# Operands of two cross attentions made beside router, preparation and self-attention of the first batch

## What was changed

`context_operands` is gone. Keys and values are made in the router's block, on PE between the router's own products (`keys_values`), evicted by ACT from three banks of their own. The operands become work of the first region, ordered by its list scheduler: CA and CC (A1 and its row), CW (VW1), CV (V0T), VP, VB, KB and SPL (layouts and the split of the row), one batch after another, each stored from the one buffer of the later stages (STA, STK, STV, STW, STC). Weights and intermediates lie in buffers that stand idle then: wk1, wv1, and later V0A, V0B and V1, in the upper eight heads of QS, v1 and kv0 in those of KS, K1 in prob, probT and hid, wq1 and wo1 in wf1 and wf2. The rows KEEP_ROW and below of the upper heads are filled (FILL) once the last batch's operands are made, and only then are these heads stacked. The maxima of groups 0 and 1 now wait for the stacks of the lower eight heads alone, those of groups 2 and 3 for the upper. The scheduler places a product of the ring by what its eviction waits for too, in every region.

```diff
     def maxima(g, *after):
...
-            needs = [("sp", "STACK", hf, x) for hf in range(1 if i < 4 else 2) for x in range(4) if g == 0]
+            needs = [("sp", "STACK", hf, 2 * x + g // 2) for hf in range(1 if i < 4 else 2) for x in range(2)] + [("sp", "KEEP", g // 2, 0)]
...
+    if not post:
+        for u in range(B):
+            for x in range(2 * BANKS):
+                op("pe", "CA", u, x, 0.53, ("pe", "CA", u, x - 1))
+                op("act", "CA", u, x, 0.31, ("pe", "CA", u, x), ("sp", "STA", u - 1, 0))
+            for c in range(BANKS):
+                op("pe", "CC", u, c, 0.53, ("pe", "CC", u, c - 1))
+                op("dve", "CC", u, c, 0.38, ("pe", "CC", u, c), ("dve", "SPL", u - 1, 0))
+            op("dve", "SPL", u, 0, 5.3, *each("dve", "CC", u, BANKS), ("sp", "STC", u - 1, 0))
+            op("dve", "KB", u, 0, 1.4, ("sp", "STK", u - 1, 0))
+            op("dve", "VB", u, 0, 1.4, *each("pe", "CV", u - 1, NCH))
+            for x in range(8):
+                op("act", "VP", u, x, 0.9, *each("pe", "CW", u - 1, NCH))
+            for c in range(NCH):
+                n = sum(cc == c for cc, _ in SPANS) + (c == NCH - 1)
+                op("pe", "CW", u, c, 0.43 * n, ("pe", "CW", u, c - 1), *each("act", "VP", u, 8))
+                op("act", "CW", u, c, 0.27, ("pe", "CW", u, c), ("sp", "STW", u - 1, 0))
+                op("pe", "CV", u, c, 0.22, ("pe", "CV", u, c - 1), ("dve", "VB", u, 0))
+                op("dve", "CV", u, c, 0.2, ("pe", "CV", u, c), ("sp", "STV", u - 1, 0))
+            for name, needs, lands in (("STA", each("act", "CA", u, 2 * BANKS), 8.0), ("STK", [("dve", "KB", u, 0)], 4.0),
+                                       ("STV", each("dve", "CV", u, NCH), 4.0), ("STW", each("act", "CW", u, NCH), 8.0),
+                                       ("STC", [("dve", "SPL", u, 0)], 2.0)):
+                op("sp", name, u, 0, 0.45, *needs, lands=lands)
+        op("pool", "FILL", 1, 0, 4.5, *[k for k in ops if k[:3] in (("dve", "VB", B - 1), ("act", "VP", B - 1), ("dve", "KB", B - 1))])
+        op("pool", "FILL", 0, 0, 4.5, *[k for k in ops if k[:3] in (("pe", "CV", B - 1), ("pe", "CW", B - 1))])
...
-            op("sp", "STACK", hf, i, 2.55, ("sp", "SPILL", hf, i), lands=5.2)
+            above = [("pool", "FILL", i // 2, 0)] if i % 2 else []
+            op("sp", "STACK", hf, i, 2.55, ("sp", "SPILL", hf, i), *above, lands=5.2)
...
         if in_ring(k):
+            d = drain(k)
+            for a in ops[d][2]:
+                if a in end and a != k:
+                    at = max(at, end[a] + landing(a, d[0]) - ops[k][0] - LAND["pe"])
...
-        context_operands(nc, a, scr, early, early_in)
...
+        Q_above, K_above = (x[:, 8:, :].rearrange("p h n -> p (h n)").bitcast(F32) for x in (QS, KS))
+        wk1, wv1 = (Q_above[:, x * KD * D1:(x + 1) * KD * D1].rearrange("p (k n) -> p k n", k=KD) for x in range(2))
+        v1 = K_above[:, 0:F1 * B * M].rearrange("p (f b m) -> p f b m", f=F1, b=B)
...
+                keys_values(0, 4)
...
+                keys_values(4, 6)
...
+                keys_values(6, 8)
...
+                keys_values(8, len(KV))
...
-        pool.memset(QS[KEEP_ROW:P, :, :].bitcast(F32), 0.0).then_inc(zeroed, 1)
...
+                pool.memset(QS[KEEP_ROW:P, 0:8, :].bitcast(F32), 0.0).then_inc(r_made, 1)
...
+                pool.memset(KS[KEEP_ROW:P, 0:8, :].bitcast(F32), ONE_PAIR).then_inc(r_made, 1)
...
-                        dve.memset(KS[KEEP_ROW:P, :, :].bitcast(F32), ONE_PAIR).then_inc(zeroed, 1)
...
+                        elif s == "CW":
+                            pe.wait_ge(wo1_in, 16)
+                            pe.wait_ge(v1_made, len(V1_PIECES) * (t + 1))
+                            o, ready = take(pe, s, t, i)
+                            pairs = [(V1[:, x, :], wo1[:, f, :]) for x, (c, f) in enumerate(SPANS) if c == i]
```

More of the change, by code:

```diff
@@ L55, with v1_pieces @@
 PARTS = 3
+SPANS = [(c, f) for c in range(NCH) for f in range(F1) if f * 2 * M < (c + 1) * P and (f + 1) * 2 * M > c * P]
+def v1_pieces():
+    pieces = []
+    for n, (c, f) in enumerate(SPANS):
+        for i in range(2):
+            lo, hi = max(c * P, (2 * f + i) * M), min((c + 1) * P, (2 * f + i + 1) * M)
+            if lo < hi:
+                pieces.append((n, f, i, lo - c * P, hi - c * P, lo - (2 * f + i) * M))
+    return pieces
+V1_PIECES = v1_pieces()
 Q_SLOTS = (0, 1, 0, 0, 1, 2)
@@ L166, in maxima @@
         op("sp", "ROWS", g, 0, 2.2, ("act", "ROWS", g, 0), lands=2.0)
+    if not post:
[23 more added lines that the diff above has]
+        op("pool", "FILL", 0, 0, 4.5, *[k for k in ops if k[:3] in (("pe", "CV", B - 1), ("pe", "CW", B - 1))])
+        op("sp", "KEEP", 0, 0, 1.8, lands=3.0)
+        op("sp", "KEEP", 1, 0, 0.9, ("pool", "FILL", 0, 0), ("pool", "FILL", 1, 0), lands=3.0)
+        op("sp", "LDF", 0, 0, 0.9, *[k for k in ops if k[:3] in (("pe", "CA", B - 1), ("pe", "CW", B - 1))])
+        op("sp", "LDS", 0, 0, 1.4, ("dve", "SPL", B - 1, 0))
+        for t in range(TT):
+            op("sp", "LDX", t, 0, 0.45, ("sp", "KEEP", 1, 0))
     if post:
@@ L661, in layers @@
         mask_rows, mask_cols = sb("mask_rows", [P, S], BF16), sb("mask_cols", [P, H, M], BF16)
-        prob = [sb(f"prob{i}", [P, NCH * P]) for i in range(2)]
-        probT = sb("probT", [P, NCH, P])
-        hid = sb("hid", [P, FT, 2 * P])
+        work = sb("work", [P, 3 * NCH * P + FT * 2 * P])
+        prob = [work[:, i * NCH * P:(i + 1) * NCH * P] for i in range(2)]
+        probT = work[:, 2 * NCH * P:3 * NCH * P].rearrange("p (c n) -> p c n", c=NCH)
+        hid = work[:, 3 * NCH * P:].rearrange("p (f n) -> p f n", f=FT)
         mask_in = hid[0:M, 0, :].bitcast(U8)
-        attnT, x2T, q0T, o0T, x4T = (sb(n, [P, KD, P]) for n in ("attnT", "x2T", "q0T", "o0T", "x4T"))
-        xn = {k: sb("xn_" + k, [P, D]) for k in ("LN1", "SAO", "CO0")}
+        turned, xn3 = sb("turned", [P, 5, KD, P]), sb("xn3", [P, 3, D])
+        attnT, x2T, q0T, o0T, x4T = (turned[:, x] for x in range(5))
+        xn = {k: xn3[:, x, :] for x, k in enumerate(("LN1", "SAO", "CO0"))}
         NORMS = ("LN1", "SAO", "CO0", "CO1")
@@ L695, in layers @@
         hi_ready, rest_ready, mid_ready, parts_ready = (sem(n) for n in ("hi_ready", "rest_ready", "mid_ready", "parts_ready"))
-        spilled, stacked = [sem("spilled0"), sem("spilled1")], [sem("stacked0"), sem("stacked1")]
+        spilled, stacked = [sem("spilled0"), sem("spilled1")], [[sem(f"stacked{f}{t}") for t in range(2)] for f in range(2)]
+        v0_made, k0_made, v1_made, parted = sem("v0_made"), sem("k0_made"), sem("v1_made"), sem("parted")
+        q_filled, k_filled = sem("q_filled"), sem("k_filled")
+        st_a, st_k, st_v, st_w, st_c = (sem(n) for n in ("st_a", "st_k", "st_v", "st_w", "st_c"))
         vec = sem("vec")
@@ L734, in _ @@
                                    pattern=[[0, 1]], channel_multiplier=-1).then_inc(r_pool64, 1)
-                pool.wait_ge(early_in, 16 * len(early))
+                for u in range(B):
+                    pool.memset(work[:, u * NCH * P:u * NCH * P + HM], 0.0).then_inc(k1_zero, 1)
+                pool.wait_ge(expo_in, 16)
                 pool.wait_ge(r_var, TT)
@@ L792, in _ @@
                 dve.wait_ge(r_vec, TT + 4)
+                dve.wait_ge(r_normed, TT)
                 dve.tensor_copy(keep_rows[:, 0, :], kept_tokens).then_inc(r_rows, 1)
@@ L797, in _, with keys_values @@
                 dve.tensor_copy(mask_cols[0:M, :, :], identb[0:M, 0:M].unsqueeze(1).broadcast_to([M, H, M])).then_inc(r_vec, 1)
+            @block.scalar
+            def _(act):
+                act.dma_start(expo[:], a["half"].partition_broadcast(P)).then_inc(expo_in, 16)
+                for n in bias:
+                    act.dma_start(bias[n], a[n]).then_inc(key_in, 16)
+                act.dma_start(brow, a["bo1"]).then_inc(key_in, 16)
+                for n in cols:
+                    act.dma_start(cols[n][:], a[n]).then_inc(r_in, 16)
+                act.dma_start(rw1, a["rw1"]).then_inc(r_in, 16)
+                act.dma_start(rw2, a["rw2"]).then_inc(r_in, 16)
+                act.wait_ge(key_in, 16 * (len(bias) + 2))
+                for n, (m, f) in enumerate(KV):
+                    o = kv_bank[n % 3][:, 0:B * M]
+                    act.wait_ge(kv_mm, n + 1)
+                    if m == "wk1":
+                        act.wait_ge(k1_zero, B)
+                        for i in range(2):
+                            r = slice(i * DK, (i + 1) * DK)
+                            last = act.activation(K1[r, :, f, i, :], o[r].rearrange("p (b m) -> p b m", b=B), ACT.Identity, bias=bias["bk1"][r, f:f + 1])
+                        last.then_inc(kv_ev, 1)
+                        continue
+                    dst, bs = {"wk0": (kv0[:, 0], "bk0"), "wv0": (kv0[:, 1], "bv0"), "wv1": (v1, "bv1")}[m]
```

(184 more changed lines are left out.)

338 lines of the change are left out of this document (74 added, 264 removed).

## The computation

```python
B, S, D, H, M = 4, 1024, 256, 16, 77          # DH = 16, FF = 1024, DK = 64
x = layernorm(tgt, n1); qkv = x @ qkv_w.T      # layer 0
block_repr = k.reshape(B, nb, 64, D).mean(2)
r = relu(block_repr @ r_w1.T + r_b1) @ r_w2.T + r_b2
keep0 = sigmoid(r[0, :, 0]) > 0.5              # from batch 0, used for all batches
scores = where(keep0 x keep0, q k^T / sqrt(D), NEG); causal: -inf
tgt += softmax(scores) @ v @ sa_out_w.T + sa_out_b
k0, v0 = memory @ wk.T + bk, memory @ wv.T + bv
tgt += softmax(q0 k0^T / sqrt(16)) @ v0 @ ca_out_w.T + ca_out_b
tgt += relu(layernorm(tgt, n3) @ ff_w1.T + ff_b1) @ ff_w2.T + ff_b2
k1, v1 = ctx @ Wk + bk, ctx @ Wv + bv          # layer 1
out = softmax(where(mask, -1e9, (tgt @ Wq + bq) k1^T / 8)) @ v1 @ Wo + bo + tgt
out = layernorm(out, ln)
```

## Where the time went without the edit

| | before |
|---|---|
| median of 3 runs | 1760.71 us (1759.58 to 1760.8) |
| the profiled execution | 1763.14 us, span 1761.4 us |
| PE busy | 1572.9 us (89%) |
| DVE / ACT / POOL busy | 1019.0 / 940.9 / 253.6 us |
| mean granted clock of TensorE | 0.95 |
| moved by DMA | 91.00 MB |

### Profiler output for the unedited kernel

How to read it: one execution, slowest core, us unless ns; L and a number is a source line. 1 busy time by engine, 2 the same in 40 slices (tenths; PEclk the granted TensorE clock), 3 DMA queues, 4 the chain that set the end, 5 groups by cost and what they waited for, 6 DMA issues and landing times. The chain is left out here.

```text
span 1761.4 us, 29302 instructions
## 1 busy us (share of the span) xinstructions
PE 1572.9 (89%) x9866; PEld 1072.7 (61%) x9866; DVE 1019.0 (58%) x2083; ACT 940.9 (53%) x2807; POOL 253.6 (14%) x441
## 2 busy tenths in 40 slices
PE   7767379979999999969999999979999999889998
PEld 5545234346776765546776755457776755477886
DVE  3545376537677566447766567266866567165544
ACT  3532136656636646547555655656465554575543
POOL 2002000032110101141110100142110101231112
PEclk9886689979999999989999999979999999999999
DMA  6354800036400000038200000049000000100000
GB/s 201 155 203 88 144 2 3 2 104 141 82 2 7 14 2 13 20 109 172 48 8 2 13 8 7 20 141 174 14 7 5 10 8 13 70 29 1 7 7 12
DMA packets 63734, 91.00 MB, mean 52 GB/s; under 512 B 8533, under 2 KB 57738, under 8 KB 60730
## 3 DMA queue, kind: packets, MB, share of 16 engines
q1 hardware_dynamic: 63586, 89.08, 19.7%
HBM read 57.34 MB, written 31.65 MB: 51 GB/s over the span
## 5 line engine op out<-in xcount | busy, mean ns | idle before, releaser
L1292 DVE TENSOR_REDUCE mxp<-bank 128x1 f32<-128x512 f32 (+3 forms) x608 | 358.4, 655 | 104.3 <-PE bank L991 85.2
L1165 ACT ACTIVATE U<-bank 128x512 f32<-128x512 f32 (+3 forms) x768 | 326.5, 500 | 168.7 <-PE bank L1032 130.0
L1222 ACT ACTIVATE prob<-bank,neg 128x77 f32<-128x77 f32 x1024 | 241.6, 354 | 86.3 <-DVE neg L1342 84.2
L989 PE MATMUL bank<-KS,QS 128*128 128x512 bf16 (+3 forms) x768 | 198.7, 336 | 42.0 <-DMA KS<-scr_parts 26.1
L1029 PE MATMUL bank<-QS,KS 128*128 128x512 bf16 (+3 forms) x768 | 203.7, 333 | 10.8 <-DMA QS<-scr_mrow 7.9
L1285 DVE TENSOR_TENSOR cur<-bank,cur 128x256 f32<-128x256 f32 x128 | 54.2, 423 | 226.2 <-PE bank L1002 225.5
L1231 ACT COPY probT<-bank 128x512 f32<-128x512 f32 (+1 forms) x192 | 91.1, 534 | 172.0 <-PE bank L1093 171.8
L964 POOL TENSOR_SCALAR norms<-norms 128x1 f32<-128x1 f32 x120 | 29.8, 248 | 1004.8 <-DVE norms L1281 1004.6
L1045 PE MATMUL bank<-U,V 128*17 128x512 f32 (+3 forms) x1536 | 161.7, 493 | 9.4 <-ACT U L1173 5.0
L1029 PEld LDWEIGHTS bank<-QS,KS 128*128 128x128 bf16 x768 | 69.6, 98 | 137.4 <-issue 86.0
L1002 PE MATMUL bank<-A,x4T 128*128 128x308 f32 x512 | 152.2, 424 | 0.0
(11 more groups left out here) (166 smaller groups left out, 2356.5 us busy)
## 6 DMA issues: line engine op xcount, KB each, us to landing
scr_parts<-U SPq DMA_DIRECT2D x32, 384.0 KB, 7.0
QS<-scr_parts SPq DMA_DIRECT2D x32, 256.0 KB, 6.2
KS<-scr_parts SPq DMA_DIRECT2D x32, 256.0 KB, 5.5
scr_VW<-c_VW SPq DMA_DIRECT2D x4, 1280.0 KB
VW<-scr_VW SPq DMA_DIRECT2D x4, 1280.0 KB, 12.7
scr_A<-c_A SPq DMA_DIRECT2D x4, 1232.0 KB
A<-scr_A SPq DMA_DIRECT2D x4, 1232.0 KB
QS<-scr_parts SPq DMA_DIRECT2D x32, 128.0 KB, 6.0
```

Source lines behind the costliest of these rows:

```text
L989: last = pe.matmul(o[:, c:c + w], QS[:, h, i * P:(i + 1) * P], KS[:, h, k0:k0 + w], start=True, stop=not diag)
L1165: act.activation(probs[:, t % 2, i, n0:HALF], o[:, n0:HALF], ACT.Exp).then_inc(free, 1)
L1222: last = act.activation(prob[k][:, h * M:(h + 1) * M], o[:, r * M:(r + 1) * M], ACT.Exp, bias=neg16[:, k, h:h + 1])
L1292: dve.reduce_max(mxp[:, part, hd:hd + per, tile], o[:, 0:per * w].rearrange("p (h n) -> p h n", h=per), AX.X).then_inc(free, 1)
```

## Measured

The kernel now needs 1.5% less time.

The changed kernel takes 1734.63 us (median of 4, 1732.39 to 1736.72) against 1760.76 us before (median of 4): ratio 0.9851, 95% interval 0.9833 to 0.9869, or 26 us less. The forecast was 1698 us, with a range of 1676 to 1722, so the kernel became faster as forecast, but by less than half of the 63 us.

What follows compares the result with a forecast made beforehand. The prediction took the changed part to be bound by a row of stages that can't overlap. Its terms, -116 +14 +36 -7 +10 = -63 us, gave 1698 us, range 1676 to 1722.

Steps and rivals of the forecast that it cites:

- What made the kernel faster: Front of the kernel: the router starts when x has landed, at about 9 us, so some 116 us leave.
- The longer router block: Router's block: keys and values (24.09 us of PE) go beside the router's 22 us, whose PE mostly waits; +14 us.
- Half of the operands' work hidden: First region: of 72.1 us of PE work for the operands, 36 us hidden in idle PE and 36 lengthen the region.
- The lent upper heads (+10 us): First region: upper heads wait for the last operand, a fill and their stacks, while stores share the queues; +10 us.
- The fill taken out of the region (-7 us): Start of the first region: the big fill, 6.92 us before the change, leaves it; -7 us.
- Loops unchanged: Looped regions: no term in the sum; slower case of 20 us lost in each of three, kernel slower at chance 0.04.

## Review

### Why the prediction had the direction and not the size

**What made the kernel faster: right.** The forecast said that the router needs nothing of the 119 us of context work ahead of it and would start when x has landed, at about 9 us, 116 us earlier. It starts at 7.98, 118.0 us earlier, and the first region starts 93.2 us earlier, at 54.60 us. That is the main cause of the outcome. The work that stood ahead of the router came back in three places: the router's block is 24.8 us longer, the first region 52.4, and everything from the start of the loop 10.1 (times of the profiled executions), so that -118.0 became -30.7 (-26 us in the median). The forecast had +14, +39 and 0. The gain came out 2.0 us better than forecast and the three places 10.8, 13.4 and 10.1 us worse, which is the whole miss of 32 us. The steps that failed are these three.

**The longer router block: the size was off.** The forecast let keys and values (24.09 us of PE) fit beside a router whose PE mostly waits, at +14 us. The windows show the router's block before, then after the change with a stretch of it (start and end; its length; busy us of PE, PE's weight loads, DVE, ACT and POOL; granted clock, DMA share, GB/s):

```profile
125.94:147.76 21.82, 10.40 (x46) 10.12 (x46) 12.24 (x36) 0.00 (x0) 6.45 (x19) 0.50 0.29 103
```

```profile
20.00:40.00 20.00, 17.99 (x64) 15.25 (x65) 1.24 (x5) 4.69 (x10) 5.72 (x2) 0.57 0.20 61
...
7.98:54.60 46.62, 37.03 (x126) 28.33 (x126) 10.51 (x36) 15.49 (x29) 13.83 (x22) 0.82 0.36 132
```

The router had 10.40 us of PE work, keys and values 24.09. These 34.5 us were to fit into a block of 36, which leaves PE next to no idle time. It got 9.6 us: 4.6 until the loads had landed that PE waits for ahead of its first product (at 12.59 us; the biases are among them), 2.7 for ScalarE, and 2.3 later on. The work itself took 37.0 us. From 20 to 40 us PE was busy for 18 us at a granted clock of 0.57, so for most of them at the lower of its two levels, 1.2 and not 2.4 GHz; the 31 us in which the old kernel made keys and values ran at 1.00. Eight of their products took 4.46 us in that stretch, and 48 of them 12.69 us behind it, at 1.00, which is 2.1 for eight. So a price from a stretch at full clock was carried into one that is not, but the idle time is the larger part of the 10.8 us.

About 5 us of them were ScalarE's: it issued the small loads until 19.3 us before it could evict the first product. With these loads issued by SyncE the block ended at 49.46 and not 54.60 us; PE did not stand still there, and 32 small products of the router took 3.63 and not 6.82 us. The Trainium skill says in DMA: Bandwidth & Descriptors, section Issuing engines are not separate DMA queues, that issuing on several engines only saves the sequencer's time to initiate a DMA, usually small beside the transfer; what it saved one engine here it took from another that had evictions to do, and that was not small.

**Half of the operands' work hidden: near in the sum, and partly by luck.** Of the 72.1 us of PE work the forecast let 36 be hidden in idle PE, and 36 lengthen the region. Without the standstill at its end the region grew by 41.6 us (52.4 less 10.8). But only 17.9 us were hidden in idle time. The rest never appeared: PE's busy time in the region rose by 59.5 us and not by 72.1, as the same products came cheaper (more on this below). The idle time was also counted too high, as 48 us, where the old kernel had 44 up to 240 us and 40.4 up to the row maxima of group 0; 20.9 of these are still idle. Behind that point PE was busy for 121.6 of 137.1 us before the change, and there PE is busy for 36.8 us more and the region 49.2 us longer, standstill included.

**The standstill ahead of the loop: left out.** PE stands still for 12.7 us there, 10.8 more than before. It waits for the feed-forward weights and the store of the last A1 (the product of Wq1 and K1), which are issued at 317 and 318 us, when the buffers are no longer in use; the store is 10.6 us under way. This is most of the 13.4 us by which the region was mis-sized. Without A1 and its row the standstill was 2.0 us, the last stretch fell from 49.3 to 31.9 us, and the kernel took 1714.5 us, 22 us less by the ratios. With A1 made ahead of group 1's scores the standstill was 2.0 us as well, but the stretch of group 2, which now held the products, grew by 26.8 us, and the kernel took 1734.08 us, no clear change. So what is placed behind group 0 costs its time wherever it lies there. Whether another order could use the 20.9 us in which PE is still idle ahead of group 0 stays open.

**The lent upper heads (+10 us): no cost of its own was found.** With the layouts in tiles of their own, so that nothing was lent, group 1 took 40.9 and not 55.4 us, but the last stretch 70.8 and not 49.3, and the kernel 1736.73 us, the same. The lending does hold group 1 up; what PE does meanwhile it need not do later.

**The fill taken out of the region (-7 us): nothing was gained by it.** A fill of 3.18 us stands there now in place of 6.92. VectorE began its work on the parts to be stacked 8.7 us after the region's start before the change and 9.0 us after it, for PE now makes products of the operands first. The two terms of 10 and -7 nearly cancel, which is luck: with 36 us they made the 39 that stand against 41.6 measured.

**Loops unchanged: wrong.** The forecast named the loops as the way to a slower kernel, at 20 us each, and put them into the sum at 0. They cost something between. With the old order back in the three looped regions alone the kernel took 1718.98 us, ratio 0.9753 against 0.9851, and their rounds took 1158.75 us against 1169.85 (1162.49 before the change), so the term is 7 to 11 us. The order differs because the maxima of group 0 wait for half of the stacks and are scheduled earlier. That this order is the cause is shown; the way is not: PE then meets a wait of up to 2.0 us for the stack of K in each round, but its idle time grows by only 1.9 us in all, and the other 9.2 us are busy time of the same 7020 products. With 11 us for this term alone the forecast would have been 1709.

### What to carry to other kernels

When a serial stage is folded into a later one, count PE's idle time only up to the point where that stage saturates, use no more than a part of it (half was used here), and charge everything that is placed behind it at full price; then look at what is issued last, since a buffer lent until the end turns its reload and its last store into a standstill at the barrier (12.7 us here). A dependency that is relaxed for one region in a shared scheduler changes all regions that use it: compare their orders, and keep the old rule where nothing is gained. Before an engine is given loads to issue, look at what that engine must do next, and who waits for it.

### What was not expected of the hardware

The same products got cheaper where PE had more to do: in the first region, up to the row maxima of group 0, the granted clock rose from 0.74 to 0.90, and the 24 products of 512 columns for these maxima fell from 501 to 448 ns each. PE's busy time rose only by 22.7 us although the rows of the operands' products in that stretch add up to 36.3; ten products of the preparation, which add up to about 4 us, also moved behind it. Rows can't simply be added, either: those of A1 and its row add up to 33.5 us in the changed kernel, and PE's busy time fell by 23.0 us without them. The Trainium skill says in Perfetto Trace Analysis, section Identifying the Most-Contended Engine, that the busy share of matmuls is a poor measure of how close TensorE is to its limit, because pipelined instructions look smaller in the trace; this trace agrees in that durations of one group overlap with those of the next.

Two small columns of 0.5 KB (rb1 and rb2) kept ScalarE's queue for 4.53 us when they were issued at 9.07 us, behind fifteen other loads of the same queue; on SyncE's queue, issued at 19.76 us, the same two took 0.91 us.

```profile
9.07 4.53 ACTq L637 DMA_DIRECT2D rb<-in_rb  x2
```

```profile
19.76 0.91 SPq L538 DMA_DIRECT2D rb<-in_rb  x2
```

The last region has the same order of instructions in every kernel here. It took 228.09 us before, 230.83 after the change and 228.27 with the loops in the old order: differences of 3 us in one profiled execution say nothing. So 2.7 of the 10.1 us behind the start of the loop may be scatter.
